# A gate computed with its weights at rest, and the last output projection begun inside the last quad

## The chip, the cores and the metric

The kernel runs on one core of a Trainium2 chip, as one launch. The metric is the device time of one execution in microseconds; less is better. The engines are TensorE (PE, whose weight loads are listed as PEld), VectorE (DVE), ScalarE (ACT), GpSimd (POOL) and SyncE (SP, which only issues DMAs here). Each engine works through its own program in order; they meet only at semaphores.

## What is computed

Two transformer layers over `x` of shape (8, 1024, 256) in fp32. Cut to what matters here:

```python
xn = layernorm(x)
x = x + causal_attention_16_heads(xn) + routed_experts(xn)      # layer 0
xn = layernorm(x)
x = x + hyperbolic_attention_16_heads(xn) + butterfly_ffn(xn)   # layer 1, no mask

# routed_experts, a token t of 256 values, 8 experts:
logits = xt @ router_w + router_b            # (tokens, 8)
probs = softmax(logits); gate = max(probs); idx = argmax(probs)
y = gate * (xt @ expert_w[idx] + expert_b[idx])

# end of hyperbolic_attention:
out = out @ Wo.T
return project(project(mu) + out * 0.1)      # project needs sqrt(1 + sum of squares) of each row
```

## The kernel before

**Blocks and quads.** A block is one of the 8 batch entries in one layer, so there are 16. Their order is: layer 0 of entries 0 and 1, then layer 1 of entry b and layer 0 of entry b+2 in turn (`BLOCKS`). Blocks 0, 1, 3, 5, 7, 9, 11 and 13 are of layer 0. A block has four quads of four heads; quad n belongs to block n // 4, and there are 64 (`NP_`).

**Stages.** A quad's attention is done in two passes. The first (`max` stages, L946, with a causal addition L950 in layer 0) makes scores with queries on the partitions, of which VectorE takes row maxima (L1263); `max_join` and `max_turn` (L1019) turn them, VectorE splits them into three bf16 parts (L1284 to L1290), and SyncE writes these into three rows of `qstack` (L847). The second pass (`score`, L915) makes scores with keys on the partitions from `qstack` and `kstack`, maxima already subtracted; ScalarE takes exponentials (L1126), GpSimd masks the diagonal tiles of layer 0 (L1673), and `product` (L934) multiplies by the values, four heads at once in four column groups. `heads` (L1014) turns the result of one half of the queries back and VectorE divides it into `tok`. `stack` is the 12 DMAs (L840, L842) that lay queries and keys of a quad ahead into `qstack` and `kstack`.

**The routed experts** of a layer-0 block: `router` (L977) makes the logits, VectorE adds the bias (L1392); `route_a` to `route_c` make softmax and one-hot rows; `rank` (L983, L984) counts tokens per expert on PE; `rank_a` and `rank_b` on VectorE make each token's place and the list of the tiles' experts (last instruction L1473); `scatter` is eight indirect DMAs by GpSimd (L1713), which sort the tokens into `sorted_x`. For each of 15 tiles of 128 tokens, `tile_in` on SyncE waits for the scatter, reads the tile's expert from `tile_ex` (L874) and loads weights and tokens (L878, L880), `tile_turn` (L989) transposes them on PE and `expert` (L995) multiplies.

**The end of a block**: for each of four pairs of token tiles `o_turn` (L1026) transposes `tok`, ScalarE copies it to `turned` (L1180), and `o_proj` (L1035) projects it. In layer 1 VectorE and GpSimd then make the projection onto the hyperboloid (L1546 to L1561, with a power on GpSimd at L1738), and `store` writes (L866).

**The order.** Nothing of the order is written by hand. `stages()` lays stages into nine streams, each with due times spread over the quads in which they belong, and `Desk.run` lays them into one list: it keeps a clock for each engine from a table of costs (`PE_COST`, `AFTER`), looks at what each stage needs (`needs`), and takes the stage with the earliest due time among those that could start. Every engine's program walks this one list and issues its part of each stage. So a stage's place on SyncE's or GpSimd's queue follows from the list, and a queue stands while its first entry waits.

## Time and profile before

| | us |
|---|---|
| median of 3 runs | 4136.56 |
| lowest, highest | 4136.32, 4137.43 |
| the profiled execution, its own time | 4140.15 |
| its span | 4138.4 |
| PE, DVE, ACT, POOL busy in it | 3896.9, 2868.3, 2321.2, 757.1 |

The profile is of one execution. The median is of other executions, so durations are compared with 4140.15 and the difference is then carried to the median. The mean granted clock of TensorE over the span is 0.973 of full speed. In rows of the trace a name such as L915 is a line of the kernel; `<-` stands between what is written and what is read; the number in brackets at a row's end is how long the engine was idle before it, and what ended that. PE records of fp32 matmuls stand double (x8 for four matmuls).

### The profile page before, as it was taken

What the parts mean: (1) busy time and instruction counts of PE and PEld (TensorE: products, weight loads), DVE (VectorE), ACT (ScalarE), POOL (GpSimd) and SP (SyncE); (2) the same over time, 40 slices, a digit from 0 to 9 for tenths busy, and PEclk for the clock granted to TensorE, in tenths of its full rate; (3) what the DMA queues carried; (4) which work ended last, traced back from release to release, by engine and by line L of the source; (5) the groups of instructions that cost most, each with busy time, mean ns of one, the idle gap of its engine ahead of it and who ended that gap; (6) DMA issues with size and microseconds to landing.
All of it is one profiled execution on the core that took longest, in us unless ns stands there. A gap on an engine that the chain in (4) does not pass through costs nothing.

```text
span 4138.4 us, 58856 instructions
## 1 busy us (share of the span) xinstructions
PE 3896.9 (94%) x21408; PEld 1861.6 (45%) x21408; DVE 2868.3 (69%) x5862; ACT 2321.2 (56%) x4121; POOL 757.1 (18%) x832
## 2 busy tenths in 40 slices
PE   6898999999979999999999999999999999999997
PEld 3444444445434444444444444444444445544442
DVE  6687486676756767757777658776587675776773
ACT  2565455655546555665556655666456654566665
POOL 2212111122110231102211122111221013111100
PEclk8899999999989999999999999999999999999999
DMA  6343232343222422333332422324242342212210
GB/s 190 73 85 88 50 65 46 72 90 67 43 42 54 90 51 42 53 63 88 43 52 44 77 69 42 52 52 83 63 52 42 65 89 53 38 31 26 30 19 11
DMA packets 159185, 246.93 MB, mean 60 GB/s; under 512 B 32177, under 2 KB 83633, under 8 KB 157617
## 3 DMA queue, kind: packets, MB, share of 16 engines
q1 hardware_dynamic: 152272, 225.60, 29.4%
q0 software_dynamic: 6144, 16.79, 1.6%
q8 instruction: 171, 2.80, 0.3%
q14 instruction: 118, 0.96, 0.1%
q10 hardware_dynamic: 480, 0.79, 0.1%
HBM read 96.01 MB, written 44.83 MB: 34 GB/s over the span
## 4 chain that ended last, share of the span: by engine, by line
PE 78%; DVE 5%; DMA 4%; ACT 4%; issue 4%; SPq 3%; POOL 2%; POOLq 0%; DVEq 0%; ACTq 0%
PE pv L934 17%; PE bank L915 16%; PE bank L946 13%; PE bank L1069 5%; PE bank L1059 5%; PE bank L1006 5%; PE bank L1051 3%; PE bank L1043 2%; PE bank L995 2%; PE bank L1035 2%; DVE maxes L1263 2%; ACT prob L1126 2%; PE bank L968 2%; DMA out<-acc 1%; SPq L840 1%
## 5 line engine op out<-in xcount | busy, mean ns | idle before, releaser
L1126 ACT ACTIVATE prob<-bank 128x512 f32<-128x512 f32 (+1 forms) x3264 | 1801.3, 589 | 1312.6 <-PE bank L915 1298.7
L1263 DVE TENSOR_REDUCE maxes<-bank 128x1 f32<-128x512 f32 (+3 forms) x3264 | 2001.6, 672 | 462.3 <-PE bank L946 342.0
L915 PE MATMUL bank<-qstack,kstack 99*128 99x512 bf16 (+3 forms) x3584 | 1125.1, 364 | 81.0 <-DVE maxes L1263 37.8
L946 PE MATMUL bank<-kstack,qstack 96*128 96x512 bf16 (+3 forms) x3584 | 1010.0, 362 | 46.6 <-DVE maxes L1263 31.7
L934 PE MATMUL pv<-prob,values 128*17 128x512 f32 (+3 forms) x7168 | 872.9, 559 | 46.2 <-POOL prob L1673 29.5
L915 PEld LDWEIGHTS bank<-qstack,kstack 99*128 99x128 bf16 x3584 | 313.5, 98 | 867.4 <-ACT prob L1126 315.5
L946 PEld LDWEIGHTS bank<-kstack,qstack 96*128 96x128 bf16 x3584 | 337.5, 98 | 466.6 <-DVE maxes L1263 114.2
L1673 POOL TENSOR_SCALAR_AFFINE_SELECT prob<-prob 128x512 f32<-128x512 f32 x256 | 164.6, 653 | 805.8 <-ACT prob L1126 805.6
L934 PEld LDWEIGHTS pv<-prob,values 128*17 128x17 f32 x7168 | 119.6, 96 | 383.0 <-issue 187.2
L1059 PE MATMUL bank<-normT,wexp 128*128 128x256 f32 x1024 | 262.3, 380 | 3.8 <-ACT prob L1126 2.7
L1069 PE MATMUL bank<-wcon,hid 128*128 128x256 f32 x1024 | 255.2, 382 | 4.3 <-ACT hid L1198 3.1
L1687 POOL TENSOR_SCALAR part<-rest 128x512 bf16<-128x512 f32 x128 | 81.6, 637 | 900.9 <-DVE rest L1509 895.1
L1069 PEld LDWEIGHTS bank<-wcon,hid 128*128 128x128 f32 x1024 | 193.3, 191 | 55.5 <-issue 9.2
L1059 PEld LDWEIGHTS bank<-normT,wexp 128*128 128x128 f32 x1024 | 191.2, 190 | 48.7 <-ACT prob L1126 4.5
L1683 POOL TENSOR_TENSOR rest<-rest,part 128x512 f32<-128x512 f32 x64 | 74.4, 1162 | 655.2 <-DVE part L1516 655.1
L950 PE MATMUL bank<-causal,ident_bf 128*128 128x128 bf16 (+2 forms) x704 | 173.6, 247 | 0.0
L1689 POOL TENSOR_TENSOR part<-rest,part 128x512 bf16<-128x512 f32 x128 | 149.1, 1165 | 10.7
L1006 PE MATMUL bank<-srcT,w0qk 128*128 128x512 f32 x256 | 139.2, 633 | 1.1 <-ACT srcT L1143 1.1
L995 PE MATMUL bank<-w_tile,xT_tile 128*128 128x256 f32 x480 | 137.0, 411 | 0.1
L1006 PE MATMUL bank<-srcT,w1qk 128*128 128x512 f32 x256 | 130.4, 605 | 0.0
L1478 DVE TENSOR_TENSOR y_tile<-bank,w_tile 128x256 f32<-128x256 f32 x120 | 50.4, 420 | 112.0 <-PE bank L995 111.6
L1570 DVE TENSOR_TENSOR hid<-bank,bexp 128x512 f32<-128x512 f32 x128 | 87.6, 684 | 54.0 <-PE bank L1059 54.0
(181 smaller groups left out, 3241.4 us busy)
## 6 DMA issues: line engine op xcount, KB each, us to landing
qstack<-part SPq DMA_DIRECT2D x384, 128.0 KB, 5.8
kstack<-part SPq DMA_DIRECT2D x378, 128.0 KB, 6.3
w_tile<-in_expert_w SPq DMA_DIRECT2D x120, 384.0 KB, 3.0
x_tile<-sorted_x SPq DMA_DIRECT2D x120, 128.0 KB, 3.1
sorted_y<-y_tile SPq DMA_DIRECT2D x120, 128.0 KB, 1.7
acc<-in_x SPq DMA_DIRECT2D x8, 1024.0 KB, 5.7
x_scratch<-acc SPq DMA_DIRECT2D x32, 256.0 KB, 2.1
acc<-x_scratch SPq DMA_DIRECT2D x8, 1024.0 KB, 4.8
```

The source lines that it names most:

```text
L915: m = pe.matmul(bank[:, k * (HALF - c0):(k + 1) * (HALF - c0)], c.kstack[slot][0:SROWS + MROWS, head, kt * P:(kt + 1) * P], c.qstack[slot] ...
L934: m = pe.matmul(c.pv[32 * j:32 * j + VC, c0:HALF], c.values[bi % 2][:, kt, QH * quad + j, :], c.prob[o.rank[kind, args] % 2][:, j, c0:HALF ...
L946: m = pe.matmul(bank[:, k * width:(k + 1) * width], c.qstack[slot][0:SROWS, head, t * P:(t + 1) * P], c.kstack[slot][0:SROWS, head, half * ...
L950: m = pe.matmul(bank[:, 0:many * width].rearrange("p (m w) -> p m w", m=many)[:, :, width - P:width], c.ident_bf[:], c.causal[:].rearrange ...
L995: m = pe.matmul(bank[:, 0:D], c.xT_tile[:, k, :], c.w_tile[:, k, :], start=(k == 0), stop=(k == KC - 1))
L1006: m = pe.matmul(bank[:], c.wqk[L][:, i, quad, :], c.srcT[bi % 2][:, i, half * HALF:(half + 1) * HALF], start=(i == 0), stop=last)
L1059: m = pe.matmul(bank[:, i * QUARTER:(i + 1) * QUARTER], c.wexp[:, k, (2 * hp + i) * P:(2 * hp + i + 1) * P], c.normT[:, k, q * QUARTER:(q ...
L1069: m = pe.matmul(bank[:, half * D:(half + 1) * D], c.ffn_hidden()[:, ht, half * P:(half + 1) * P], c.wcon[:, ht, :], start=(ht == 0), stop= ...
L1126: act.activation(c.prob[step_ % 2][:, j + 1 - many:j + 1, c0:HALF], bank[:, 0:many * (HALF - c0)].rearrange("p (m w) -> p m w", m=many), A ...
L1263: dve.tensor_reduce(c.maxes[n % 2][:, half, j + 1 - many:j + 1, t], bank[:, 0:many * width].rearrange("p (m w) -> p m w", m=many), AX, ALU ...
L1673: pool.affine_select(out=view, in_=view, compare_op=ALU.is_ge, fill=0.0, base=0, pattern=[[0, QH], [1, P]], channel_multiplier=-1).then_in ...
L1689: pool.tensor_tensor(c.part[2][:, cols], c.rest[:], c.part[1][:, cols], ALU.subtract).then_inc(s["pool_lo"], 1)
```

## The change

The router multiplies the other way round. Before, the normed tokens `srcT` were the stationary operand, in 16 matmuls of 8 columns each (8 tiles of tokens, two halves of the 256 values), and the logits came out with tokens on the partitions. Now the gate's weights `rw` (128 x 8) are stationary and 512 tokens stream by: four matmuls, for two halves of the tokens in two column groups of one bank. The logits come out with experts on the partitions. ScalarE copies them into `turned` (two copies of 8 x 512), a new stage `router_turn`, twice, transposes four tiles each on PE, and VectorE adds the bias in two instructions of four tiles. The planner's costs for the router fall from 1.9 to 0.9, with 0.4 for each `router_turn`.

In the last block, `o_turn` of the first two pairs needs only the heads of the first half of the queries, and the first two pairs' stages are due in the last quad's second half (from 63.6 to 63.95) instead of after it.

```diff
@@ router_stages @@
-    return [(kind, (bi,)) for kind in ("router", "route_a", "route_b", "route_c", "rank", "rank_a", "rank_b", "scatter")]
+    first = [("router", (bi,)), ("router_turn", (bi, 0)), ("router_turn", (bi, 1))]
+    return first + [(kind, (bi,)) for kind in ("route_a", "route_b", "route_c", "rank", "rank_a", "rank_b", "scatter")]
@@ PE_COST, AFTER @@
-"router": 1.9
+"router": 0.9, "router_turn": 0.4
-    "router": [("dve", 0.25)]
+    "router": [("act", 1.2)], "router_turn": [("dve", 0.25)]
@@ needs @@
+    if kind == "router_turn":
+        return [("router", args[:1])] + ([("router_turn", (a, 0))] if args[1] else [])
+    if kind == "route_a":
+        return [("router_turn", (a, 1))]
...
-        return [("heads", (NQ * a + 3, 1))] + ([("o_proj", (a, args[1] - 1))] if args[1] else [])
+        return [("heads", (NQ * a + 3, args[1] // 2 if a == NBL - 1 else 1))] + ([("o_proj", (a, args[1] - 1))] if args[1] else [])
@@ stages @@
-    chain += spread(finish_stages(NBL - 1), NP_, NP_ + 1)
+    ending = finish_stages(NBL - 1)
+    chain += spread(ending[:len(ending) // 2], NP_ - 0.4, NP_ - 0.05) + spread(ending[len(ending) // 2:], NP_, NP_ + 1)
@@ tensor_program @@
-            for t in range(TT):
-                for k in range(KC):
-                    m = pe.matmul(bank[:, t * NE:(t + 1) * NE], c.srcT[bi % 2][:, k, t * P:(t + 1) * P], c.rw[:, k, :],
-                                  start=(k == 0), stop=(k == KC - 1))
+            for k in range(KC):
+                for half in range(2):
+                    m = pe.matmul(bank[32 * half:32 * half + NE, :], c.rw[:, k, :],
+                                  c.srcT[bi % 2][:, k, half * HALF:(half + 1) * HALF], start=(k == 0), stop=(k == KC - 1))
+            m.then_inc(s["pe_fill"], 1)
+        elif kind == "router_turn":
+            bi, half = args
+            pe.wait_ge(s["act_fill"], o.after("act_fill", "router", bi))
+            rows = slice(32 * half, 32 * half + NE)
+            for t in range(4):
+                m = pe.transpose(bank[:, t * NE:(t + 1) * NE], c.turned[rows, t * P:(t + 1) * P], c.ident[rows, rows])
...
+            if t2 in (0, 2):
+                pe.wait_ge(s["dve_fill"], o.after("dve_fill", "heads", NQ * bi + NQ - 1, t2 // 2 if bi == NBL - 1 else 1))
             if t2 == 0:
-                pe.wait_ge(s["dve_fill"], o.after("dve_fill", "heads", NQ * bi + NQ - 1, 1))
                 pe.wait_ge(s["weights_rest"], 16 * REST_WEIGHTS)
@@ scalar_program @@
+        elif kind == "router":
+
+            act.wait_ge(s["pe_fill"], o.after("pe_fill", "router", *args))
+            act.copy(c.turned[0:NE, :], bank[0:NE, :])
+            act.copy(c.turned[32:32 + NE, :], bank[32:32 + NE, :]).then_inc(s["act_fill"], 1)
@@ vector_program @@
-            dve.tensor_tensor(c.logit[:], bank[:, 0:TT * NE].rearrange("p (t n) -> p t n", t=TT),
-                              c.rb[:].rearrange("p (o n) -> p o n", o=1).to_broadcast((P, TT, NE)),
+            dve.tensor_tensor(c.logit[:, 4 * half:4 * half + 4, :], bank[:, 0:4 * NE].rearrange("p (t n) -> p t n", t=4),
+                              c.rb[:].rearrange("p (o n) -> p o n", o=1).to_broadcast((P, 4, NE)),
```

With the new costs the planner's list changes nearly everywhere. Three places of it follow; line numbers of the changed kernel are higher by 6 to 14.

SyncE's queue, from the last DMAs of quad 17's stack on to the first expert tile of block 5. L840 and L842 are DMAs of a stack (L846 and L848 after), L847 writes the maxima of quad 18 (L853 after), L874 to L880 load a tile (L880 to L886 after). Before:

```order
L842 DMA kstack1<-part1 16x4x1024
L874 TENSOR_LOAD tile_ex1
...
L878 ISA
L878 DMA w_tile<-in_expert_w 128x768
L880 DMA x_tile<-sorted_x1 128x256
L840 DMA qstack2<-part0 16x4x1024
L842 DMA kstack2<-part0 16x4x1024
...
L842 DMA kstack2<-part1 16x4x1024
L847 DMA qstack0<-mpart 1x32x128 x3
```

After:

```order
L848 DMA kstack1<-part1 16x4x1024
L853 DMA qstack0<-mpart 1x32x128 x3
L846 DMA qstack2<-part0 16x4x1024
L848 DMA kstack2<-part0 16x4x1024
...
L848 DMA kstack2<-part1 16x4x1024
L880 TENSOR_LOAD tile_ex1
...
L884 ISA
L884 DMA w_tile<-in_expert_w 128x768
L886 DMA x_tile<-sorted_x1 128x256
```

The write of the maxima stood behind the tile's load and behind the 12 DMAs of the next stack; it now stands ahead of both, and the tile's load behind the stack.

PE from the rank matmul of block 3 to the first expert tile of that block (L989, now L1002). Before:

```order
L983 MATMUL bank<-one_hot,tri 128x64
L984 MATMUL bank<-one_hot,ones 128x64
...
L1014 MATMUL bank<-ident,headsT 128x128 x4
...
L968 MATMUL bank<-w0v,srcT 128x256 x8
...
L968 MATMUL bank<-w0v,srcT 128x256 x8
...
L1006 MATMUL bank<-srcT,w0qk 128x512
...
L1006 MATMUL bank<-srcT,w0qk 128x512
L989 MATMUL bank<-ident,x_tile 128x128 x2
```

After:

```order
L996 MATMUL bank<-one_hot,tri 128x64
L997 MATMUL bank<-one_hot,ones 128x64
L921 MATMUL bank<-qstack,kstack 128x512 x2
L940 MATMUL pv<-prob,values 17x512 x4
L974 MATMUL bank<-w0v,srcT 128x256 x16
...
L1019 MATMUL bank<-srcT,w0qk 128x512 x2
...
L1027 MATMUL bank<-ident,headsT 128x128 x4
...
L940 MATMUL pv<-prob,values 17x512 x4
...
L1002 MATMUL bank<-ident,x_tile 128x128 x2
```

Before, 46 rows lie between rank and tile, now 22; what is left out are scores (L915, now L921), maxima (L946, L950, now L952, L956), products (L934, now L940) and, before, two pieces of the feed-forward (L1059).

PE at the end of the kernel: scores L915 (now L921), products L934 (L940), heads L1014 (L1027), transposes of `tok` L1026 (L1040), projection L1035 (L1049). Before:

```order
L915 MATMUL bank<-qstack,kstack 128x512 x4
L934 MATMUL pv<-prob,values 17x512 x4
L915 MATMUL bank<-qstack,kstack 128x512 x2
L934 MATMUL pv<-prob,values 17x512 x4
L1014 MATMUL bank<-ident,headsT 128x128 x4
L1026 MATMUL bank<-ident,tok 128x128 x4
L1035 MATMUL bank<-w1o,turned 128x256 x4
L1026 MATMUL bank<-ident,tok 128x128 x4
L1035 MATMUL bank<-w1o,turned 128x256 x4
L1026 MATMUL bank<-ident,tok 128x128 x4
L1035 MATMUL bank<-w1o,turned 128x256 x4
```

After:

```order
L921 MATMUL bank<-qstack,kstack 128x512 x2
L1040 MATMUL bank<-ident,tok 128x128 x4
L921 MATMUL bank<-qstack,kstack 128x512 x2
L940 MATMUL pv<-prob,values 17x512 x4
L1049 MATMUL bank<-w1o,turned 128x256 x4
...
L1040 MATMUL bank<-ident,tok 128x128 x4
...
L1049 MATMUL bank<-w1o,turned 128x256 x4
...
L940 MATMUL pv<-prob,values 17x512 x4
L1027 MATMUL bank<-ident,headsT 128x128 x4
L1040 MATMUL bank<-ident,tok 128x128 x4
L1049 MATMUL bank<-w1o,turned 128x256 x4
L1040 MATMUL bank<-ident,tok 128x128 x4
```

Two of the four pairs now stand among the last quad's scores and products; behind the last product are the other two.

On GpSimd the scatter of block 1 stood, before, behind the mask of key tile 4 of quad 1's second half of queries and ahead of that of key tile 5; it now stands ahead of the mask of key tile 4. On PE the product of key tile 4 follows the rank matmul after 10 scores, 8 maxima pieces and 2 products.

## Rows read from the trace of the kernel before

**Rows 1.** The page, busy time, share of the span and instructions of each engine.
```profile
PE 3896.9 (94%) x21408; PEld 1861.6 (45%) x21408; DVE 2868.3 (69%) x5862; ACT 2321.2 (56%) x4121; POOL 757.1 (18%) x832
```

**Rows 2.** Waits of PE: total us, times, longest us; L915 is the score.
```profile
PE bank L915 <- DMA qstack<-mpart: 22.3, 2, 21.7
```

**Rows 3.** Windows: stretch, length, each engine's busy time, clock, DMA share, GB/s.
```profile
1229.00:1239.00 10.00, 4.38 (x14) 0.87 (x15) 0.52 (x1) 2.19 (x4) 0.00 (x0) 0.50 0.39 43
2083.00:2356.00 273.00, 269.53 (x1478) 125.31 (x1476) 192.02 (x375) 171.50 (x299) 33.63 (x31) 0.99 0.30 56
2356.00:2582.00 226.00, 211.52 (x1196) 104.69 (x1193) 164.38 (x348) 114.59 (x210) 60.88 (x68) 0.98 0.34 63
4061.00:4113.00 52.00, 41.81 (x255) 9.51 (x247) 3.74 (x11) 41.90 (x82) 0.00 (x0) 1.00 0.01 1
```

**Rows 4.** Timeline, end of quad 17: start, us, engine, line, operands, idle before.
```profile
1209.59 0.28 DVE L1290 TENSOR_TENSOR mpart<-mrest,mpart 32x128 bf16<-32x128 f32 x1
...
1214.45 0.97 POOL L1713 DMA_INDIRECT sorted_x<-tok,place  x1 [2.02 <-issue]
...
1226.28 1.86 SPq L847 DMA_DIRECT2D qstack<-mpart  x3
...
1234.62 1.01 PE L915 MATMUL bank<-qstack,kstack 99*128 99x512 bf16 x2 [21.67 <-DMA qstack<-mpart]
```

**Rows 5.** Timeline, block 3, from the rank matmul to the first expert tile.
```profile
728.77 0.20 PE L983 MATMUL bank<-one_hot,tri 128*128 128x64 bf16 x1
...
738.44 0.17 DVE L1473 CAST tile_ex<-moved 128x16 int32<-128x16 f32 x1
...
756.74 0.41 PE L989 MATMUL bank<-ident,x_tile 128*128 128x128 f32 x2 [2.42 <-DMA x_tile<-sorted_x]
```

**Rows 6.** Timeline, rank matmul and cast of the tile list, blocks 0 and 7.
```profile
33.09 0.21 PE L983 MATMUL bank<-one_hot,tri 128*128 128x64 bf16 x1 [6.61 <-DVE one_hot L1413]
...
37.68 0.17 DVE L1473 CAST tile_ex<-moved 128x16 int32<-128x16 f32 x1
...
1692.07 0.19 PE L983 MATMUL bank<-one_hot,tri 128*128 128x64 bf16 x1
...
1700.97 0.18 DVE L1473 CAST tile_ex<-moved 128x16 int32<-128x16 f32 x1
```

**Rows 7.** Timeline, block 1: rank matmul, first scatter DMA, the product behind the mask.
```profile
170.64 0.19 PE L983 MATMUL bank<-one_hot,tri 128*128 128x64 bf16 x1
...
183.63 1.06 POOL L1713 DMA_INDIRECT sorted_x<-tok,place  x1 [4.08 <-DVE tile_ex L1473]
...
196.00 1.48 PE L934 MATMUL pv<-prob,values 128*17 128x384 f32 x8 [11.02 <-POOL prob L1673]
```

**Rows 8.** Groups by line: busy us, mean ns, idle before; the router's loads and matmuls.
```profile
L977 PEld LDWEIGHTS bank<-rw,srcT 128*128 128x128 f32 x256 | 32.4, 206 | 2.5 <-DVE maxes L1263 1.1 <-issue 0.7
...
L977 PE MATMUL bank<-rw,srcT 128*128 128x8 f32 x256 | 31.8, 265 | 0.0
```

**Rows 9.** Chain that ended last, at quad 17: start, us, engine and line.
```profile
1196.66 0.86 PE bank L1059 x4
...
1197.74 0.98 PE pv L934 x8
```

**Rows 10.** Timeline, last quad's products, one output pair, VectorE's first step of it.
```profile
4081.22 1.05 PE L934 MATMUL pv<-prob,values 128*17 128x512 f32 x8 [0.53 <-ACT prob L1126]
...
4083.77 1.05 PE L934 MATMUL pv<-prob,values 128*17 128x512 f32 x8 [0.53 <-ACT prob L1126]
...
4123.40 0.60 PE L1026 MATMUL bank<-ident,tok 128*128 128x128 f32 x4
...
4124.77 1.97 PE L1035 MATMUL bank<-w1o,turned 128*128 128x256 f32 x8 [0.77 <-ACT turned L1180]
...
4128.05 0.69 DVE L1546 TENSOR_SCALAR moved<-bank 128x512 f32<-128x512 f32 x1
...
4131.94 0.69 DVE L1546 TENSOR_SCALAR moved<-bank 128x512 f32<-128x512 f32 x1
```

## What the change was expected to do

> **What bounds the kernel now.** I read the page first. The profiled execution took 4140.15 us, its span is 4138.4 us, and TensorE (PE) is busy in 3896.9 us of it, 94% [rows 1]. So an edit is worth what it takes from PE's own work or from PE's idle time, 241.5 us in all. The table of stretches says where that idle time is not. From 2083 to 2356 us, where the running attention is mostly that of the second layer, PE is busy in 269.53 of 273 us; from 2356 to 2582 us in 211.52 of 226 [rows 3]. Those two make one pair of blocks, and there are six such pairs, so the regular part has 3.5 + 14.5 = 18 us of idle time in some 499. The rest is in single places. Next I read PE's waits: the longest is one of 21.7 us, for a DMA that writes row maxima into `qstack` [rows 2]. The timeline around it, and around the other places that the new order touches, carries the rest of the argument.
>
> **The change, part by part.** The two edits are small, but the planner computes the order of all stages anew with a cheaper router and two more stages, so rows move on every engine. I cost five terms.
>
> A. The ending. After the last product the last block's four output pairs run one by one on VectorE and GpSimd: the same step starts at 4128.05 and at 4131.94, 3.9 us apart, and the four steps are the whole tail [rows 10]. The change puts two of the four pairs among the last quad's scores and products. That takes 2 x 3.9 = 7.8 us from the tail. In the last quad PE gets four more pieces: twice four transposes (0.60) and a projection (1.97) [rows 10], 5.1 us. From 4061 to 4113 us PE is busy in 41.81 of 52 us, and ScalarE, which feeds it, in 41.90 [rows 3]. The products start 2.55 us apart, and each waits 0.53 us for ScalarE [rows 10]. PE and ScalarE work in turns there, and neither has slack of 2 us at one time. The transposes should hide in the 0.5 us by which PE idles in each cycle; of each projection I take 1.4 us as exposed, and 0.2 us for the copy of `turned`, which takes ScalarE from the exponentials: 2 x 1.6 = 3.2. VectorE has 3.74 us of work in the whole stretch [rows 3], so its part of the two pairs is covered. A = -7.8 + 3.2 = -4.6 us; the bounds are -7.8 (all hidden) and -7.8 + 5.1 + 1.2 = -1.5 (nothing hidden, two copies of 0.6 too).
>
> B. The router. Before, 16 matmuls of 8 columns take 31.8 us in eight blocks, 3.98 each; each loads 128 columns of weights, 206 ns in the mean [rows 8]. After, two halves of 512 tokens, two matmuls each, stand in two column groups. The nearest row is the product: four fp32 matmuls of 512 columns in four column groups take 0.98 us, while 512 such columns over the full array take 0.86 us (L1059, two matmuls of 256) [rows 9]. Two rounds side by side are thus 2 x 0.98 = 1.96. The eight transposes of `turned` are no longer than the transposes of 128x128 with 0.60 for four [rows 10], less what overlaps: 0.55 x 2 = 1.10. For the two new places in the order I add 0.2 each, a weight load that nothing covers. 1.96 + 1.10 + 0.40 = 3.46, 0.5 us less per block, and -4 us in eight. Bounds: -0.9 x 8 = -7 with the loads covered, and the rival below in which the halves don't overlap. The two copies on ScalarE and the split addition on VectorE are off PE's path: what follows the router is a chain that PE doesn't wait for at once (its end is D and E). The two neighbouring pieces of the chain also bound what a change of the column grouping costs: 0.98 - 0.86 = 0.12 us [rows 9]. The Trainium skill has a rule on that (TensorEngine Tiling (Array Packing), Key Properties): changing the tiling mode drains TensorE. By the rule each router would pay for one more such change; by the rows that is at most 0.12 x 8 = 1 us, and the sum would be 1 us higher.
>
> C. The long wait. It is in block 5, at the end of quad 17. The second attention of quad 18 begins with L915, which needs the row maxima in `qstack`. Their last split on VectorE (L1290) is done at 1209.87, but the DMA that writes them is issued at 1226.28, and PE starts at 1234.62 after 21.67 us of idleness [rows 4]. In between, SyncE's queue stood behind the expert tile's load, which waits for the scatter on GpSimd whose last DMA is issued at 1214.45, and then behind the 12 DMAs of the next stack. In the new order the `mpart` DMA comes ahead of both, and the tile's load behind the stack. It can then go out at about 1210. PE has some 5 us of work left at that point before the score, and here the path from the issue to PE's start took 8.3 us (1234.62 - 1226.28), while the DMA engines had just been given the stack's 12 transfers. With this path 3.3 us of the wait stay; with free engines I expect none. I take the stall as gone: -21.7. Behind it PE's granted clock was 0.50, the lower of its two levels, for 10 us, with 4.38 us of work [rows 3]; at full clock that is 2.2 us less. C = -23.9; with the rest of 3.3 it is -20.6.
>
> D. The first expert tile of block 3. Before, from the rank matmul (728.77) to the cast of the tile list on VectorE (738.44) 9.7 us pass, and from there over eight scatter DMAs to the tile's transposition on PE (756.74) 18.3 us; PE waits 2.42 of these 28.0 and so has 25.5 us of its own in between [rows 5]. The new order puts the tile's transposition after less of PE's work: 16 matmuls of 256 columns for the values at 0.43, 2 of 512 for a projection at 0.86, 2 products at 0.98 [rows 9], heads at 0.6, 7 scores that I put at a quarter of 0.86, 0.22, and 6 pieces of maxima with their masks at 0.3: 14.5 us. VectorE's own part of the chain is 4.6 us where nothing else is queued [rows 6] and 9.7 with others in between. So the chain needs 22.9 to 28.0 us, and the wait becomes 8.4 to 13.5 us. Less work is now in between on VectorE, so I take 6 + 18.3 - 14.5 = 9.8, that is +7 (bounds +6 and +11).
> The same sum for blocks 5, 7, 9, 11 and 13 gives no wait: priced in the same way, PE has 28.3 us of work between rank and tile in the new order (26 scores, 25 maxima, 6 products, 7.2 us of values, 4.0 of other pieces), and the chain needs 8.9 + 18.3 = 27.2 by block 7 [rows 5, 6].
>
> E. Block 1. Here the scatter runs on GpSimd ahead of a causal mask. Before, the first of its DMAs starts at 183.63, 13.0 us after the rank matmul, and the product behind the next mask starts 12.4 us later, having waited 11.02 [rows 7]. In the new order the scatter stands one key tile earlier, with about 6.2 us of PE's work ahead of the product that then waits. With 9 us (between 5.1 and 13.0) to the first DMA: 9 + 12.4 - 6.2 = 15.2, 4.2 more than before. E = +4, bounds 0 and +8.
>
> F. The rest of the order changes as well, but the pieces are the same and PE idles little there; I take 0.
>
> Sum: -4.6 - 4 - 23.9 + 7 + 4 = -21.5. Against the profiled execution 4140.15 - 21.5 = 4118.7; this execution was 3.6 us above the median of the three timed runs, 4136.56, so the forecast for the median is 4136.56 - 21.5 = 4115.1 us.
>
> **Rivals.**
> 1. The halves of the router don't run side by side. Then four matmuls take 4 x 0.86 = 3.44 instead of 1.96, +1.5 x 8 = +11.8: 4126.9. For it speaks that the router has two column groups in one bank, where the trace shows four; against it that the product's rows show that fp32 matmuls of different column groups overlap at all.
> 2. The wait for `qstack<-mpart` stays or moves. Any block of the first layer may hold it, since SyncE's queue is one, and a tile's load that waits for the scatter blocks all behind it. Then C is 0: 4115.1 + 23.9 = 4139.0, no change. For it speaks that the wait exists in one block of six only, an accident of the order, and a new order has new accidents; against it that in the order of all six blocks the `mpart` DMA now stands ahead of the stack and of the tile's load.
> 3. Slower: the wait of D comes in all five later blocks of the first layer too. The new order gives 28.3 us of PE's work between rank and tile where block 7 needed 27.2, a margin of 1.1 us. If VectorE's share there rises from 8.9 us to 15 (its queue is fuller where maxima of two quads meet), each of the five blocks waits 5 us, and the clock falls behind each wait as it did at 1229. To end slower than 4144.8 it needs +30, that is 6 us in each of the five: 4145 and more, I take 4147. It decides from a chain of some 34 us on.
> 4. The new order also takes from the regular idle time. Of the 18 us per pair 14.5 lie where the first layer's attention runs. If it loses 2.3 us in each of the six pairs: 4115.1 - 14 = 4101.
>
> **How the numbers follow.** The measurement tells 0.2%, 8.3 us, from no change: faster is below 4128.3, slower above 4144.8. The forecast has 0.60, with its own range of 4107 to 4122 from the bounds of its terms; rival 1 has 0.10, rival 2 has 0.12, rival 3 has 0.05, rival 4 has 0.13. Faster are the forecast, rivals 1 and 4: 0.83; same 0.12; slower 0.05. The range leaves out rivals 2 and 3 (0.17) and takes in 1 and 4: 4100 to 4131.
>
> **What would show it.** A: two of the four steps of VectorE's tail before the last product, and the end some 8 us after it less than now. B: the router's rows at 1.9 to 2.0 us in blocks of full clock; 3.4 would be rival 1. C: no wait of PE for `qstack<-mpart` above 2 us; the granted clock at 0.9 or more where it was 0.50. D and E: waits of PE for `x_tile<-sorted_x` near 10 us in block 3 and for the mask near 15 us in block 1. Wrong would be the forecast if these waits appear in the later blocks, or if the two long stretches of [rows 3] show more than 18 us of idle time for the same work.

## The result, and the profile after

The changed kernel takes 4094.56 us in the median (4091.78 to 4099.77), where the kernel before takes 4136.44. The ratio is 0.9896, with a 95% interval from 0.9881 to 0.9911. A second set of runs beside another set of before gave 4090.42 us (4087.78 to 4092.70), a ratio of 0.9873 (0.9856 to 0.9891). So the change brings 42 us in the first set and 51 in the second, at least twice the 21.5 that was forecast, and the time lies below the range. The profiled execution took 4093.43 us, its span is 46.7 us shorter than that of before.

The page, its span and busy time:

```profile
span 4091.7 us, 58649 instructions
...
PE 3873.4 (95%) x21280; PEld 1829.6 (45%) x21280; DVE 2869.4 (70%) x5870; ACT 2331.7 (57%) x4137; POOL 756.7 (18%) x832
```

PE's busy time fell by 23.5 us, its idle time from 241.5 to 218.3 us, by 23.2. [rows 1] had 3896.9 us busy. PE's waits (total, times, longest):

```profile
PE bank L921 <- DVE maxes L1282: 37.7, 11, 6.7
PE bank L952 <- DVE maxes L1282: 31.2, 44, 4.6
PE pv L940 <- POOL prob L1692: 31.1, 32, 14.3
PE bank L1002 <- DMA x_tile<-sorted_x: 16.5, 13, 6.9
...
PE bank L952 <- DMA kstack<-part: 5.5, 2, 4.1
...
PE bank L921 <- DMA qstack<-mpart: 2.6, 2, 1.8
```

The wait for `qstack<-mpart` of [rows 2], 22.3 us in all, is down to 2.6. The other sums are near what they were, but for two: the longest wait for the causal mask was 11.0 us [rows 7] and is 14.3, and there is a new wait of 7.6 us in block 0, of which more below. Windows (stretch, length, busy time of PE, PEld, DVE, ACT and POOL, clock, DMA share, GB/s), in the order of [rows 3]; the first is the 10 us from the score that had waited so long, where the clock had been 0.50:

```profile
1199.00:1209.00 10.00, 10.00 (x51) 6.92 (x51) 9.28 (x24) 3.87 (x8) 4.01 (x4) 1.00 0.99 121
2055.00:2328.00 273.00, 269.64 (x1499) 122.23 (x1498) 200.00 (x389) 172.41 (x306) 34.81 (x33) 1.00 0.32 57
2328.00:2550.00 222.00, 207.81 (x1155) 103.55 (x1153) 155.18 (x334) 114.64 (x204) 59.38 (x66) 0.98 0.33 62
4023.00:4075.00 52.00, 43.46 (x262) 12.97 (x258) 7.42 (x22) 40.82 (x80) 1.40 (x2) 1.00 0.03 11
```

One pair of blocks had 18 us of idle time in PE; now it is 3.4 + 14.2 = 17.6. This pair gained nearly nothing in idle time. The same windows over the whole regular part, from the last `heads` of quad 17 to those of quad 62, before and after:

```profile
1240.66:4072.68 2832.02, 2742.62 (x15083) 1299.15 (x15082) 2019.47 (x4049) 1652.35 (x2910) 492.21 (x514) 0.99 0.30 54
1210.92:4032.11 2821.19, 2737.90 (x15018) 1286.62 (x15017) 2015.65 (x4049) 1658.67 (x2917) 493.56 (x517) 0.99 0.30 54
```

There PE's idle time, length less busy time, fell from 89.4 to 83.3 us, by 6.1.

Where the time went is best seen from one kind of event that both traces have in the same number: PE's start of the last `heads` of each quad.

| last heads of quad | before, us | after, us | after - before |
|---|---|---|---|
| 7 | 556.0 | 554.3 | -1.7 |
| 16 | 1140.7 | 1138.3 | -2.4 |
| 17 | 1240.7 | 1210.9 | -29.7 |
| 31 | 2086.4 | 2058.4 | -28.0 |
| 39 | 2585.0 | 2553.9 | -31.1 |
| 47 | 3083.7 | 3048.4 | -35.3 |
| 55 | 3590.4 | 3546.1 | -44.3 |
| 62 | 4072.7 | 4032.1 | -40.6 |
| 63 | 4113.9 | 4076.5 | -37.4 |
| end of span | 4138.4 | 4091.7 | -46.7 |

Three things stand out: a step of 27.3 us in quad 17, a gain of 3 to 9 us in each pair of blocks between quads 31 and 55, of which the forecast had half a microsecond, and a tail shorter by 9.3 us for 3.2 us paid in quad 63. A single row of the pairs is no price: the new order also moves work from one quad to another, and the 9.0 us between quads 47 and 55 are for the most part such work. By the traces PE has 7.8 us less work at full clock in those eight quads, where the router there gives 0.9.

**Around the terms.** The timeline at the end of quad 17, whose counterpart is [rows 4]:

```profile
1193.88 0.28 DVE L1309 TENSOR_TENSOR mpart<-mrest,mpart 32x128 bf16<-32x128 f32 x1
...
1194.19 2.91 SPq L853 DMA_DIRECT2D qstack<-mpart  x3
...
1198.19 0.59 SPq L846 DMA_DIRECT2D qstack<-part  x1
...
1198.81 0.38 PE L921 MATMUL bank<-qstack,kstack 99*128 99x512 bf16 x1
...
1216.13 0.97 POOL L1732 DMA_INDIRECT sorted_x<-tok,place  x1 [3.42 <-issue]
...
1219.76 0.74 SPq L886 DMA_DIRECT2D x_tile<-sorted_x  x1
...
1223.51 0.38 PE L1002 MATMUL bank<-ident,x_tile 128*128 128x128 f32 x2
```

The maxima are written at once, and the first score of quad 18 starts at 1198.81 without a wait. The last scatter DMA comes 17 us after it, and the first tile starts at 1223.51 without a wait. In block 3 (against [rows 5]):

```profile
746.25 0.19 PE L996 MATMUL bank<-one_hot,tri 128*128 128x64 bf16 x1
...
748.28 0.59 PE L921 MATMUL bank<-qstack,kstack 99*128 99x512 bf16 x2 [1.81 <-DMA qstack<-mpart]
...
763.09 0.58 PE L952 MATMUL bank<-kstack,qstack 96*128 96x128 bf16 x4 [4.05 <-DMA kstack<-part]
...
771.63 0.41 PE L1002 MATMUL bank<-ident,x_tile 128*128 128x128 f32 x2 [0.76 <-ACT prob L1140]
```

The first tile waits 0.76 us, not 9.8, and starts 25.4 us after the rank matmul. Two other waits stand ahead of it, 1.81 us for `qstack<-mpart` and 4.05 us for `kstack<-part`. PE is busy in 18.6 us of the stretch, of which 3.3 are lost to a half clock; so its work at full clock is 15.3 us, near the 14.5 that I had counted. In block 1 (against [rows 7]):

```profile
177.25 0.19 PE L996 MATMUL bank<-one_hot,tri 128*128 128x64 bf16 x1
...
185.60 1.06 POOL L1732 DMA_INDIRECT sorted_x<-tok,place  x1 [20.55 <-DVE tile_ex L1492]
...
197.96 1.91 PE L940 MATMUL pv<-prob,values 128*17 128x512 f32 x8 [14.33 <-POOL prob L1692]
```

The router's matmuls and the new transposes, whole run (total busy us, mean ns), against [rows 8]:

```profile
L983 PE MATMUL bank<-srcT,rw 128*8 128x512 f32 x64 | 15.1, 593 | 0.0
L991 PE MATMUL bank<-ident,turned 8*128 8x8 f32 x64 | 6.5, 212 | 7.6 <-ACT turned L1196 7.6
```

15.1 us in eight blocks are 1.89 each, and 6.5 us in sixteen groups are 0.41 each: 2.70 us a block, where 3.98 stood. The wait of 7.6 us is that of block 0: `router_turn` stands next in PE's program there, and ScalarE starts to copy the logits only at 31.67 us. The rank matmul behind it starts at 35.99 us, 2.9 us later than before [rows 6]. The ending, against [rows 10]:

```profile
4055.03 0.60 PE L1040 MATMUL bank<-ident,tok 128*128 128x128 f32 x4
...
4057.13 1.99 PE L1049 MATMUL bank<-w1o,turned 128*128 128x256 f32 x8
...
4076.45 0.63 PE L1027 MATMUL bank<-ident,headsT 128*128 128x128 f32 x4 [0.80 <-ACT headsT L1152]
...
4081.38 0.69 DVE L1565 TENSOR_SCALAR moved<-bank 128x512 f32<-128x512 f32 x1 [3.54 <-PE bank L1049]
...
4085.28 0.69 DVE L1565 TENSOR_SCALAR moved<-bank 128x512 f32<-128x512 f32 x1
```

The first projection stands between a product and four scores in the last quad; behind the last heads VectorE's step comes only twice, 3.9 us apart.

### The profile page after: what moved, and what is told of

It is laid out like the page before. It is cut to its first block, busy times and chain, and to the rows that moved or that the text cites. A ratio compares the mean times of both kernels' runs of the same rounds, so it can differ in the third digit from the quotient of the medians.

```text
span 4091.7 us, 58649 instructions
## 1 busy us (share of the span) xinstructions
PE 3873.4 (95%) x21280; PEld 1829.6 (45%) x21280; DVE 2869.4 (70%) x5870; ACT 2331.7 (57%) x4137; POOL 756.7 (18%) x832
## 4 chain that ended last, share of the span: by engine, by line
PE 77%; DVE 6%; DMA 5%; issue 4%; ACT 3%; SPq 3%; POOL 2%; POOLq 0%; DVEq 0%; ACTq 0%
PE pv L940 17%; PE bank L921 16%; PE bank L952 13%; PE bank L1083 5%; PE bank L1073 5%; PE bank L1019 4%; PE bank L1065 3%; DVE maxes L1282 3%; PE bank L1049 3%; PE bank L1057 2%; PE bank L1008 2%; PE bank L974 2%; ACT prob L1140 2%; DMA moved<-sorted_y,place 1%; DMA out<-acc 1%
## 5 line engine op out<-in xcount | busy, mean ns | idle before, releaser
L921 PE MATMUL bank<-qstack,kstack 99*128 99x512 bf16 (+3 forms) x3584 | 1116.7, 363 | 56.4 <-DVE maxes L1282 37.7
L952 PE MATMUL bank<-kstack,qstack 96*128 96x512 bf16 (+3 forms) x3584 | 1006.8, 361 | 45.8 <-DVE maxes L1282 31.2
L940 PE MATMUL pv<-prob,values 128*17 128x512 f32 (+3 forms) x7168 | 871.0, 558 | 45.4 <-POOL prob L1692 31.1
L921 PEld LDWEIGHTS bank<-qstack,kstack 99*128 99x128 bf16 x3584 | 312.5, 98 | 838.7 <-ACT prob L1140 266.6
L952 PEld LDWEIGHTS bank<-kstack,qstack 96*128 96x128 bf16 x3584 | 337.3, 98 | 445.6 <-DVE maxes L1282 116.2
L940 PEld LDWEIGHTS pv<-prob,values 128*17 128x17 f32 x7168 | 119.1, 95 | 388.4 <-issue 189.7
L956 PE MATMUL bank<-causal,ident_bf 128*128 128x128 bf16 (+2 forms) x704 | 174.9, 248 | 0.0
L1057 PE MATMUL bank<-normT,wm 128*128 128x512 f32 x256 | 118.8, 595 | 4.4 <-DVE maxes L1282 4.4
```

Source lines behind the costliest of these rows:

```text
L921: m = pe.matmul(bank[:, k * (HALF - c0):(k + 1) * (HALF - c0)], c.kstack[slot][0:SROWS + MROWS, head, kt * P:(kt + 1) * P], c.qstack[slot] ...
L940: m = pe.matmul(c.pv[32 * j:32 * j + VC, c0:HALF], c.values[bi % 2][:, kt, QH * quad + j, :], c.prob[o.rank[kind, args] % 2][:, j, c0:HALF ...
L952: m = pe.matmul(bank[:, k * width:(k + 1) * width], c.qstack[slot][0:SROWS, head, t * P:(t + 1) * P], c.kstack[slot][0:SROWS, head, half * ...
L956: m = pe.matmul(bank[:, 0:many * width].rearrange("p (m w) -> p m w", m=many)[:, :, width - P:width], c.ident_bf[:], c.causal[:].rearrange ...
L1057: m = pe.matmul(bank[:], c.wm1[:, i, mt * P:(mt + 1) * P], c.normT[:, i, half * HALF:(half + 1) * HALF], start=(i == 0), stop=last)
```

## The experiments

What the rows of the router don't show is what happens to the clock behind them. The windows of the kernel before, from the start of the router of block 7 on, and at that of block 5:

```profile
1669.00:1673.00 4.00, 4.00 (x36) 3.80 (x34) 2.20 (x4) 0.96 (x2) 0.00 (x0) 1.00 0.59 66
1673.00:1677.00 4.00, 4.00 (x16) 0.99 (x15) 1.53 (x5) 1.86 (x4) 0.00 (x0) 0.57 0.00 0
1181.00:1189.00 8.00, 8.00 (x35) 4.14 (x35) 3.96 (x7) 2.05 (x4) 1.77 (x2) 0.57 0.00 0
```

and of the changed kernel, at the same two places:

```profile
1671.00:1675.00 4.00, 4.00 (x22) 0.85 (x22) 2.19 (x4) 2.56 (x5) 1.78 (x2) 1.00 0.01 2
1675.00:1679.00 4.00, 4.00 (x25) 1.34 (x22) 3.38 (x7) 2.79 (x6) 0.00 (x0) 1.00 0.00 0
1177.00:1185.00 8.00, 8.00 (x45) 2.18 (x44) 5.57 (x11) 5.46 (x10) 1.78 (x2) 1.00 0.00 0
```

PE is busy all the time in all of them. In the kernel before, the granted clock falls to 0.50, the lower of its two levels, a few microseconds after the router has begun, and the work behind runs at half speed for 3.4 or 6.8 us. Added up, (1 - clock) gives 3.4 us each behind the routers of blocks 1, 3 and 5, 1.7 us each behind those of 7, 11 and 13, and nothing behind that of 9: 15.3 us. (Block 0's is in the start, where the clock is low in either kernel.) The fall doesn't come in the same places every time: in two more traces with the old routers, of kernels that follow below, it comes behind six and behind four of the seven. Behind the new routers it gives 0 in all seven. The forecast had left this out. Three runs test it.

Each set of runs had the kernel before beside it, whose medians are 4136 to 4144 us. Where a run is set against the changed kernel, the two figures of a difference are against its two medians, 4094.56 and 4090.42; they come from other sets, and a difference of a few microseconds between sets is not clear of noise. The three runs on the router are of one set.

**The old router in the new order.** The edit:

```diff
-            for k in range(KC):
-                for half in range(2):
-                    m = pe.matmul(bank[32 * half:32 * half + NE, :], c.rw[:, k, :],
...
+            for t in range(TT):
+                for k in range(KC):
+                    m = pe.matmul(bank[:, t * NE:(t + 1) * NE], c.srcT[bi % 2][:, k, t * P:(t + 1) * P], c.rw[:, k, :],
+                                  start=(k == 0), stop=(k == KC - 1))
...
+            act.copy(c.turned[:, 0:TT * NE], bank[:, 0:TT * NE]).then_inc(s["act_fill"], 1)
```

> The changed kernel with its whole order of stages, but the logits made the old way (16 matmuls of 8 columns in the stage `router`, one copy of 64 columns to SBUF, VectorE adds the bias from there; each `router_turn` keeps one small transpose as its signal). Theory 1 (the granted clock): the narrow matmuls themselves let TensorE's granted clock fall to 0.5 for 3 to 7 us in each layer-0 block, as the trace of before shows at 1180 and 1672 us, so this kernel costs the difference of the PE rows, 3.64 + 0.2 against 1.89 + 0.82, 1.1 us in each of eight blocks, and 1.7 to 3.4 us of clock on top: +22 to +36 us over the changed kernel, 4117 to 4131 us, and the granted clock falls behind each router. Theory 2 (the rows alone): +9 us, 4104 us, the clock stays at 1.00 behind the routers.

4121.21 us (4117.64 to 4122.86), a ratio to before of 0.9952 (0.9935 to 0.9969): 27 to 31 us slower than the changed kernel. By the rows it would be 8 x (3.64 + 0.38 - 2.70) = 10.6 us, 0.38 being the two small transposes. Windows at the router of block 7:

```profile
1678.00:1682.00 4.00, 4.00 (x31) 3.49 (x29) 2.55 (x5) 1.47 (x3) 1.08 (x2) 0.98 0.02 6
1682.00:1686.00 4.00, 4.00 (x18) 1.48 (x18) 0.69 (x1) 0.81 (x2) 0.68 (x1) 0.50 0.00 0
```

The clock falls behind seven routers (17.0 us in all by the same sum, the first block left out again). The order of stages is that of the changed kernel in every place, so it is the router's own form that does it.

**Narrow and wide work added.**

```diff
+            for t in range(TT):
+                for k in range(KC):
+                    pe.matmul(bank[:, t * NE:(t + 1) * NE], c.srcT[bi % 2][:, k, t * P:(t + 1) * P], c.rw[:, k, :],
+                              start=(k == 0), stop=(k == KC - 1))
             for k in range(KC):
                 for half in range(2):
```

> The changed kernel with the old 16 matmuls of 8 columns added in front of the four new ones in each `router` stage (their result is overwritten). The rows alone: 8 x 3.64 = +29 us, 4124 us. With a fall of the granted clock behind each of them, 1.7 to 3.4 us more per block: +43 to +56 us, 4138 to 4150 us.

4136.56 us (4133.43 to 4138.05): 42 to 46 us over the changed kernel for 29 us of matmuls. The windows at block 7:

```profile
1690.00:1694.00 4.00, 4.00 (x29) 3.96 (x30) 0.82 (x2) 0.22 (x1) 1.77 (x2) 0.72 0.00 0
1694.00:1698.00 4.00, 4.00 (x10) 0.42 (x6) 0.00 (x0) 0.49 (x1) 0.00 (x0) 0.50 0.00 0
```

```diff
+            for extra in range(4):
+                pe.matmul(bank[:], c.srcT[bi % 2][:, 0, extra * P:(extra + 1) * P], c.srcT[bi % 2][:, 1, 0:HALF],
+                          start=True, stop=True)
             for k in range(KC):
                 for half in range(2):
```

> The changed kernel with four fp32 matmuls of 512 columns over the full array added in front of the four new ones in each `router` stage: nearly the same PE time as the 16 narrow matmuls, 4 x 0.86 = 3.44 us per block. Both theories: 8 x 3.44 = +27.5 us, 4122 us, with no fall of the clock behind the routers. If the clock falls here too, it isn't the narrowness of the matmuls.

4115.97 us (4114.81 to 4116.62): 21 to 26 us more, a little under its 27.5 us of matmuls.

```profile
1681.00:1685.00 4.00, 4.00 (x12) 1.34 (x12) 1.13 (x2) 0.53 (x1) 1.77 (x2) 1.00 0.01 2
1685.00:1689.00 4.00, 4.00 (x23) 1.04 (x20) 1.54 (x3) 2.54 (x5) 0.00 (x0) 1.00 0.00 0
```

The clock stays at 1.00 there and behind the routers of all seven blocks from 1 to 13. PE's time added is nearly the same in the two kernels; the narrow form costs 20.6 us more. So the old form, matmuls of 8 columns each behind a load of 128, and not the router's length or place, lets the clock fall. Whether it is the few columns or the many loads no run separates.

**The long wait, from both sides.** First the kernel before, with SyncE's order changed alone:

```diff
+    move(desk, ids, ("stack", (20,)), ("max_turn", (18,)))
+    move(desk, ids, ("tile_in", (5, 0)), ("stack", (20,)))
```

> The kernel before with two stages moved in its list, both of SyncE alone: the stack of quad 20 and the first tile load of block 5 stand behind the write of quad 18's maxima. Theory (SyncE's queue made the wait of 21.7 us): the wait goes with its half clock, 21.7 + 2.2 = 23.9 us less, 4112.5 us where before is 4136.5 (a ratio of 0.994), and PE waits under 3.5 us for `qstack<-mpart`. Rival (the DMA engines or the scatter made it): the wait stays above 10 us, a ratio above 0.997.

4136.36 us (4128.68 to 4141.20), a ratio of 0.9986 (0.9976 to 0.9996): about 6 us of the 24. My theory had its first half right only:

```profile
1208.56 0.84 PE L927 MATMUL bank<-qstack,kstack 99*128 99x512 bf16 x2 [0.23 <-DMA qstack<-mpart]
...
1212.72 0.59 SPq L852 DMA_DIRECT2D qstack<-part  x1
...
1221.80 0.43 SPq L892 DMA_DIRECT2D x_tile<-sorted_x  x1
...
1230.00 0.66 PE L1001 MATMUL bank<-ident,x_tile 128*128 128x128 f32 x2 [18.21 <-DMA x_tile<-sorted_x]
```

The score starts with the maxima at 1208.56, but the first expert tile, now loaded behind the stack, makes PE wait 18.21 us. It starts at 1230.00, 39.5 us after the rank matmul (at 1190.50), and with 18.2 of them idle PE has only some 21 us of other work in between; in the kernel before the long wait for the maxima had hidden the tile's.

In the changed kernel the tile starts 28.9 us after the rank matmul (1194.57 to 1223.51) and doesn't wait, for two reasons. PE has 28.5 us of work in between. And the tile comes sooner: the 12 DMAs of the stack are issued from 1198.19 on, ahead of the scatter's, where here they go out from 1212.72 on, just ahead of the tile's load; from the load's issue to PE's start it is 3.8 us there and 8.2 us here. By these numbers (an estimate) either reason alone would leave a wait of 8 to 11 us; no run separates them. So the maxima ahead are not enough: the changed kernel has an early stack and a late tile on PE too. Then the changed kernel with the tile's load put ahead again:

```diff
+    move(desk, ids, ("tile_in", (5, 0)), ids[ids.index(("max_turn", (18,))) - 1])
```

> The changed kernel with the first tile load of block 5 ahead of the write of quad 18's maxima on SyncE, the stack of quad 20 still behind. Theory: SyncE waits for the scatter until about 1218 us, then writes the maxima; the score that starts at 1212.4 us in the changed kernel starts at about 1225, +13 us and some 2 us of half clock: 4110 us. Rival (the tile load is harmless alone, the 12 DMAs of the stack made the wait): +0 to 3 us, 4095 to 4098 us.

4119.07 us (4117.31 to 4121.16), a ratio of 0.9943: 25 to 29 us slower than the changed kernel. SyncE writes the maxima only behind the tile's load, and PE waits 23.17 us:

```profile
1217.88 0.43 SPq L897 DMA_DIRECT2D x_tile<-sorted_x  x1
1218.35 1.83 SPq L864 DMA_DIRECT2D qstack<-mpart  x3
...
1221.67 0.59 PE L932 MATMUL bank<-qstack,kstack 99*128 99x512 bf16 x1 [23.17 <-DMA qstack<-mpart]
```

The expectation of 13 us was too low, as it took 1212.4 for the first score of quad 18, which starts at 1198.81 in the changed kernel; from there to 1221.67 are 22.9 us. The stack's DMAs are not needed for the wait: the tile's load alone does it.

**The ending.** The first run has the kernel before with the new ending alone; the second the changed kernel with the old due time; the third with the old condition too. Shown is the due time; the first run has the change's lines on `o_turn` in `needs` and in PE's program as well.

```diff
-    chain += spread(finish_stages(NBL - 1), NP_, NP_ + 1)
+    ending = finish_stages(NBL - 1)
+    chain += spread(ending[:len(ending) // 2], NP_ - 0.4, NP_ - 0.05) + spread(ending[len(ending) // 2:], NP_, NP_ + 1)
```

> The kernel before with the change of the ending alone (the first two output pairs of the last block in the last quad). The trace of the changed kernel has the last quad's heads 3.2 us later against the rest and the tail 9.4 us shorter: -6.2 us; the sum on record had -4.6 us. The profile should show both parts; the ratio 0.9985 to 0.999.

4136.75 us (4131.61 to 4138.51), a ratio of 0.9982 (0.9973 to 0.9992), 6 to 7 us. In its trace the last quad is 3.1 us longer and the stretch from the last heads to the end 15.2 us instead of 24.5: -6.1 us, as in the changed kernel.

> The changed kernel with the old ending. +6.2 us by the trace's difference (+4.6 by the sum on record): 4099 to 4101 us. If the ending shifts nothing else, the stages up to quad 62 stand as in the changed kernel.

4091.05 us (4088.55 to 4098.70): no difference, since the edit didn't undo what it was meant to. The trace has the short tail, 15.3 us, all the same. Once `o_turn` needs only its own half's heads, the planner puts the first two pairs into the last quad without the new due time.

```diff
-        return [("heads", (NQ * a + 3, args[1] // 2 if a == NBL - 1 else 1))] + ([("o_proj", (a, args[1] - 1))] if args[1] else [])
+        return [("heads", (NQ * a + 3, 1))] + ([("o_proj", (a, args[1] - 1))] if args[1] else [])
```

> The changed kernel with the old ending in full: the old due time and the old condition that the last block's output projection needs both halves' heads. (With the old due time alone the first two pairs still went into the last quad.) Here all four pairs must run behind the last product: the tail from the last heads to the end is 24 us, not 15, and the last quad 3.2 us shorter: +6.2 us over the changed kernel of the same comparison; the sum on record would have +4.6.

4099.94 us (4095.51 to 4102.06), where the changed kernel beside it took 4090.42; the spans of the two profiled executions are 7.7 us apart. So the ending is worth 6 to 9.5 us.

> The changed kernel once more, beside the next one on the same chip, since the runs of before have spread from 4130 to 4149 us in the later comparisons. Every theory: 4090 to 4100 us, as in its first runs (4091.8 to 4099.8), and the ratio to before within 0.987 to 0.991.

The median was 4090.42, as expected; its ratio is given at the top.

**Block 1's scatter, and the norm's statistics.** Two waits of the profile after stood, somewhat shorter or as long, in the profile before: that for block 1's mask (11.0 us, now 14.3), and the six longest for the row maxima (up to 6.9 us, now 6.7). Both could be moved.

```diff
+    move(desk, ids, ("scatter", (1,)), ("score", (2, 0, 3, QH - 1)))
```

> The changed kernel with one stage moved: the scatter of block 1 on GpSimd stands behind the last masked score of the first half of quad 2, not ahead of the mask of key tile 4 of quad 1. If the wait of 14.3 us of PE for that mask comes from the scatter's place, it goes, with some 5 to 8 us of half clock behind it: 4094.6 - 20 = 4075 us (4072 to 4081). If the mask waits for something else, or the scatter holds another mask in its new place, no change: 4092 to 4098 us.

4081.32 us (4075.95 to 4083.76), a ratio of 0.9850 (0.9834 to 0.9866): 9 to 13 us less than the changed kernel, less than the 20 expected. The wait of 14.3 us is gone, the longest for a mask is 1.7:

```profile
PE pv L951 <- POOL prob L1703: 18.0, 32, 1.7
```

```diff
+    for bi in range(4, NBL - 1, 2):
+        for t in range(4):
+            move(desk, ids, ("ln_stats", (bi, t)), ids[ids.index(("ln_var", (bi,))) - 1])
```

> The changed kernel with the four `ln_stats` of blocks 4, 6, 8, 10, 12 and 14 moved on VectorE to just ahead of their `ln_var`, some 20 stages later. In the changed kernel VectorE stands there 6 to 7 us for `acc<-x_scratch`, and PE then waits 5.1 to 6.7 us for maxima, six times, each with up to 3.4 us of clock behind it. If these waits come from VectorE's queue, most of them go: 6 x 5.8 = 35 us and 6 x 2 us of clock, 4050 to 4060 us. If the wait only moves to the later steps of the norm, nothing: 4092 to 4098 us.

4071.40 us (4067.24 to 4074.11), a ratio of 0.9833: 19 to 23 us less, half of what was expected. The scores no longer wait there, but in five of the six places the transposition of the maxima now waits about 3 us for VectorE (L1045); the load is still late (VectorE waits for `acc<-x_scratch` 25.2 us in all, where it was 43.0), and it meets another of VectorE's stages:

```profile
PE pv L953 <- POOL prob L1705: 30.7, 32, 14.3
PE bank L1045 <- DVE negmax L1307: 16.5, 6, 3.8
```

> The changed kernel with the late scatter of block 1 and the late `ln_stats` together. The two are in different quads, so their gains should add: 13 us for the scatter, as its own run gave, and what the late `ln_stats` give alone; 4040 to 4050 us if those give 35 to 45.

4056.66 us (4054.28 to 4059.01), a ratio to before of 0.9795 (0.9770 to 0.9819), faster than both kernels. The two gains add: 34 to 38 us less than the changed kernel, against 28 to 36 for the two apart.

```profile
span 4055.6 us, 58649 instructions
```

## Why the prediction was wrong

The sign was right, and so was the mechanism that the sum made largest; the size was half of the measured one. By its steps, against the profiled executions, where the sum gave -21.5 and the spans differ by -46.7:

- **B, the router, was the step that failed.** I took -4 us, with -7 as the bound. At full clock the old router takes 3.64 us and the new one 2.70, which is -7.5 in eight blocks. The term was mis-sized in both of its parts: the transposes take 0.82 us a block, not 1.10, and the 0.2 us that I had added at each of two places are not in the rows. What was left out weighs more: 15.3 us of half clock from the old matmuls on. (The mean of 3.98 has 2.7 us of it inside the old rows, so 8 x (3.98 - 2.70) and the 15.3 must not be added.) The kernel before had shown it, in narrow windows behind six of its routers; I had read the router's duration and never the clock behind it. The whole term is -22.8 us, and the old router put back into the new order costs 27 to 31 us. Against it stands block 0: I had written that PE doesn't wait at once for what follows the router, and there it does, some 3 us longer than before.
- **The rule on tiling** from the Trainium skill (TensorEngine Tiling (Array Packing), Key Properties) would have made B 1 us dearer. No run here separates such a drain: the matmuls in two column groups took 1.89 us, under the 1.96 reckoned from the product's row.
- **A, the ending:** -4.6 forecast. In the trace 3.2 us are paid in the last quad, the number of the forecast, and 9.3 gained in the tail, not 7.8. The difference is the first projection of the tail: it took 3.46 us at a low clock before, and takes 1.97 now.
- **C, the long wait:** -23.9 forecast. The step in quad 17 is -27.3; the router of block 5 is 4.4 of it (0.94 us of rows and 3.4 of clock), so some -23 belong to the wait. It went as forecast, though the window of 10 us that I had called the clock behind it holds the last 5.6 us of the wait itself. By the records the half clock lasts 5 us behind the score, 2.5 us lost. The reason was only half named: moving the maxima alone brings 6 us, since the tile's wait then takes its place.
- **D, block 3:** +7 forecast. From the heads of quad 9 to those of quad 14 PE's idle time rises from 18.0 to 24.2 us: +6.2. The size was right, the place was not. I had expected one wait of 9.8 us for the tile; the trace has 0.76, and 1.81 + 4.05 us of waits for the maxima and for `kstack` ahead of it, and a clock of 0.89 from 740 to 772 us.
- **E, block 1:** +4 forecast, 14.33 - 11.02 = +3.3 measured, for the reason given.
- **F:** 0 forecast. The idle time of the pair in [rows 3] went from 18.0 to 17.6, but that from quad 17 to quad 62 fell by 6.1 us. No run takes this apart further.

These come to -22.8 - 6.2 - 23 + 6.2 + 3.3 - 6.1 = -48.6, where -46.7 were measured. Of the 1.9 us between them block 0's later rank matmul, 2.9 us, would be more than enough; single falls of the clock, which lie at different places in the two traces, are of that size too (one at 3770 us is in the changed kernel alone).

Rival 1, halves that don't overlap, is refuted by the 1.89 us. Rival 2 is refuted for the changed kernel, but the two kernels of the long wait show how near it was. Rival 3, waits for the first tile in the later blocks, came in traces only: the tile is asked for 28.9 to 30.3 us after the rank matmul, and PE waits 0.85 us in block 7 and 1.21 in block 9. Rival 4 had a time of 4101, 6 us from the median, and was right in part: the idle time of the regular part shrank, by 6.1 us and not by 14. The larger part of what the forecast missed, 18.8 us, is the router's.

## What to carry to other kernels

An instruction's price on PE is its row and what the clock does behind it: where an edit replaces many narrow matmuls by a few wide ones, read the granted clock in windows of a few microseconds behind the old ones, before the sum is made. A wait is worth only what the next one leaves of it; count the work between the producer and the next consumer as well, and look at which transfers are issued just ahead of its load, as the tile of block 5 shows. And where a planner makes the order, look at what an edit really undid: the old due time alone undid nothing.

## What the runs showed of the hardware

- Sixteen fp32 matmuls of 8 columns, each behind a load of 128, keep PE busy in 4.00 of 4.00 us by the profile, and the granted clock falls from 1.00 to 0.57 in the next 4 us. Four matmuls of 512 columns added in the same place leave it at 1.00. The Trainium skill (TensorE: Matmul & The Clock Gate, Part 1: The HAM clock gate) says that the gate goes by how busy PE has been. By the profile PE is busy in 4.00 of 4.00 us in both kernels, and the clock falls in one of them, so the profile's busy share alone doesn't tell where it falls.
- Fp32 matmuls of 512 columns in two column groups overlap: four of them took 1.89 us, where 512 such columns over the full array take 0.86 [rows 9], 3.44 for four times as many.
- Four transposes of 8x128 took 0.41 us, where four of 128x128 took 0.60 [rows 10].
